# An attention and mixture-of-experts layer: four of sixteen tiles kept on chip and taken early by the shared expert

### What is the reference?

```python
# per core: x is 2048 x 1024; ca, sa, ga, cb, sb, gb come from silu(c) @ wmod
h = layernorm(x) * (1 + ca) + sa
x1 = x + ga * attention(h)                 # causal, 8 heads, 2 latent kv heads
h2 = layernorm(x1) * (1 + cb) + sb
shared = (silu(h2 @ W_shared_gate) * (h2 @ W_shared_up)) @ W_shared_down
probs = softmax(h2 @ W_g)                  # 8 experts, the best two of each token
routed = sum over a token's two experts of prob * expert(h2)   # hidden size 512
out = x1 + gb * (shared + routed)
```

### What does the change do?

Tiles 12, 13, 14 and 15 become the shared expert's third, fourth, sixth and seventh (`ORDER`, `KEPT`). Their x1 isn't stored and loaded again: the shared result is added to x1 where it lies (`xw`), and the sum is stored. Their transposed h2 isn't loaded and made again: the gate and up products read the router's copy (`xTr`, now four buffers, two of them in page 17). The columns of h2 and rows of the shared gate and up weights are taken in the router's order to fit. The routing steps `s_c` to `s_f` come one tile later. Of the weight loads, pages 20, 21 and 4 move from behind tile 4 to behind tile 7, page 17 from the attention stage to the same place, the rest start behind tile 9 in place of 8, and page 23 (down weights) comes last. Page 1 still waits for twelve transposes, which are now those of all loaded tiles.

```diff
-SLOT = {t: t % 4 if t < 12 else t % 2 for t in range(NT)}
-EARLIER = {t: [b for b in range(t) if SLOT[b] == SLOT[t]] for t in range(NT)}
-USES = [sum(SLOT[t] == k for t in range(NT)) for k in range(4)]
+ORDER = (0, 1, 12, 13, 2, 14, 15, 3, 4, 5, 6, 7, 8, 9, 10, 11)
+KEPT = tuple(t for t in range(NT) if ORDER[t] >= 12)
+LOADED = tuple(t for t in range(NT) if t not in KEPT)
+XT_NO = {t: sum(b <= t for b in LOADED) for t in range(NT)}
+XT_NO.update({t: len(LOADED) + t - NT + 1 for t in range(NT, NT + NR)})
+SLOT = {t: n % 4 if n < 8 else n % 2 for n, t in enumerate(LOADED)}
+EARLIER = {t: [b for b in LOADED if b < t and SLOT[b] == SLOT[t]] for t in LOADED}
+USES = [sum(SLOT[t] == k for t in LOADED) for k in range(4)]
...
-    if t + 1 < NT:
+    if t + 1 < NT and t + 1 in LOADED:
         s.append(("xt", t + 1))
     if t:
         s.append(("dn", t - 1))
-    if t + 3 < NT:
-        s.append(("lh", t + 3))
-    if 2 < t + 2 < 14:
-        s.append(("ly", t + 2))
-    if t in (13, 14):
-        s.append(("ly", t + 1))
+    if t in LOADED:
+        n = LOADED.index(t)
+        if n + 3 < len(LOADED):
+            s.append(("lh", LOADED[n + 3]))
+        if 0 < n < 8:
+            s.append(("ly", LOADED[n + 2]))
+        elif n in (9, 10):
+            s.append(("ly", LOADED[n + 1]))
...
-    f = with_weights(weave(f, prep_rows(2)), [("lwo", h) for h in range(8)] + loads((15, 16, 17), UPP) + loads((16, 17), LOW))
+    f = with_weights(weave(f, prep_rows(2)), [("lwo", h) for h in range(8)] + loads((15, 16), UPP) + loads((16, 17), LOW))
...
-    s += [("lh", 0), ("lh", 1), ("lh", 2), ("ly", 0), ("ly", 1), ("ly", 2)]
+    s += [("lh", t) for t in LOADED[:3]] + [("ly", t) for t in LOADED[:3]]
...
-    early = loads((20, 21, 22, 4, 5), UPP)
-    late = loads((7, 9, 10, 11, 18, 19, 8, 23, 1, 2, 3), UPP)
+    early = loads((22, 5), UPP)
+    kept = loads((20, 21, 4, 17), UPP)
+    late = loads((7, 9, 10, 11, 8, 18, 19, 1, 2, 3, 23), UPP)
     for t in range(NT):
         s += shared_tile(t)
         s += rest[t]
         if t == 4:
             s += [("s_a", 0), ("s_b", 0)] + early
-        if t == 5:
+        if t == 6:
             s += [("s_c", 0), ("s_d", 0)]
+        if t == 8:
+            s.append(("s_e", 0))
+        if t == 9:
+            s.append(("s_f", 0))
         if t == 7:
-            s.append(("s_e", 0))
-        if t == 8:
-            s.append(("s_f", 0))
-        if t >= 8:
+            s += kept
+        if t >= 9:
             s += late[:7]
             del late[:7]
-    s += [("gat", NT), ("gat", NT + 1), ("xt", NT), ("gat", NT + 2)]
+    s += late + [("gat", NT), ("gat", NT + 1), ("xt", NT), ("gat", NT + 2)]
...
-        xTr = [high("xTr%d" % k, [128, NDC, 128], BF16, 4, 2048 * k) for k in range(2)]
+        xTr = [high("xTr%d" % k, [128, NDC, 128], BF16, (4, 17)[k // 2], 2048 * (k % 2)) for k in range(4)]
...
                 def store_x1(i):
+                    if i >= 12:
+                        return
...
                 def store_y(t):
-                    k = SLOT[t]
+                    n = ORDER[t]
                     sync.wait_ge(v_y, 2 * (t + 1))
-                    sync.dma_start(out=dy[128 * t:128 * (t + 1), :], in_=y_rows[k]).then_inc(d_y[k], 16)
+                    if t in KEPT:
+                        sync.dma_start(out=dy[128 * n:128 * (n + 1), :], in_=xw[n % NX][:]).then_inc(d_x1[n % NX], 16)
+                    else:
+                        k = SLOT[t]
+                        sync.dma_start(out=dy[128 * n:128 * (n + 1), :], in_=y_rows[k]).then_inc(d_y[k], 16)
...
-                        gpsimd.wait_ge(p_xt, 12)
+                        gpsimd.wait_ge(p_xt, len(LOADED))
                     elif k in (2, 3):
                         gpsimd.wait_ge(d_y[k], 16 * USES[k])
                     elif k in (7, 9, 10, 11, 18, 19):
                         gpsimd.wait_ge(p_map, 1)
-                    elif k == 4:
-                        gpsimd.wait_ge(p_rt, NT)
+                    elif k in (4, 17):
+                        gpsimd.wait_ge(p_u, KEPT[1 if k == 4 else 3] + 1)
...
-                        src, done = (dwsg if e == E else dwgate[e])[rows, :], d_wm[0]
+                        src, done = wsg_k[k] if e == E else dwgate[e][rows, :], d_wm[0]
...
-                        m = pe.transpose(psb[4][:, 128 * dc:128 * (dc + 1)], rows[:, 128 * dc:128 * (dc + 1)], identb[:])
+                        cols = rows.rearrange("p (a k) -> p k a", k=8)[:, dc, :] if t < NT else rows[:, 128 * dc:128 * (dc + 1)]
...
+                def x_operand(t):
+                    return xTr[ORDER[t] % 4] if t in KEPT else xT[t % 2]
...
-                    pe.wait_ge(a_xt, t + 1)
+                    if t in KEPT:
+                        pe.wait_ge(v_xr, ORDER[t] + 1)
+                    else:
+                        pe.wait_ge(a_xt, XT_NO[t])
                     claim(0)
                     for dc in range(NDC):
-                        m = expert_mm(t, ps[0][:, :], xT[t % 2][:, dc, :], dc, dc == 0, dc == NDC - 1)
+                        m = expert_mm(t, ps[0][:, :], x_operand(t)[:, dc, :], dc, dc == 0, dc == NDC - 1)
...
-                            row = y_rows[SLOT[t]][:, cols]
+                            row = xw[ORDER[t] % NX][:, cols] if t in KEPT else y_rows[SLOT[t]][:, cols]
```

More of the change, by code:

```diff
@@ L571, in load_h2 @@
                     if EARLIER[t]:
-                        sync.wait_ge(p_xt, EARLIER[t][-1] + 1)
+                        sync.wait_ge(p_xt, XT_NO[EARLIER[t][-1]])
                     elif k < 2:
@@ L576, in load_h2 @@
                         sync.wait_ge(p_s, NU)
-                    sync.wait_ge(d_h2w[t % 2], 16 * (t // 2 + 1))
-                    sync.dma_start(out=h_rows[k], in_=d_h2[128 * t:128 * (t + 1), :]).then_inc(d_hg[k], 16)
+                    n = ORDER[t]
+                    sync.wait_ge(d_h2w[n % 2], 16 * (n // 2 + 1))
+                    sync.dma_start(out=h_rows[k], in_=d_h2[128 * n:128 * (n + 1), :]).then_inc(d_hg[k], 16)
                 def load_y(t):
@@ L587, in load_y @@
                         sync.wait_ge(p_pv, NU)
-                    sync.wait_ge(d_x1[t % NX], 16 * (t // NX + 1))
-                    sync.dma_start(out=y_rows[k], in_=dy[128 * t:128 * (t + 1), :]).then_inc(d_yl[k], 16)
+                    n = ORDER[t]
+                    sync.wait_ge(d_x1[n % NX], 16 * (n // NX + 1))
+                    sync.dma_start(out=y_rows[k], in_=dy[128 * n:128 * (n + 1), :]).then_inc(d_yl[k], 16)
                 def store_y(t):
-                    k = SLOT[t]
+                    n = ORDER[t]
                     sync.wait_ge(v_y, 2 * (t + 1))
-                    sync.dma_start(out=dy[128 * t:128 * (t + 1), :], in_=y_rows[k]).then_inc(d_y[k], 16)
+                    if t in KEPT:
[3 more added lines that the diff above has]
+                        sync.dma_start(out=dy[128 * n:128 * (n + 1), :], in_=y_rows[k]).then_inc(d_y[k], 16)
                 for item in SCHED:
@@ L656, in normalise1 @@
                                          ALU.mult, ALU.add).then_inc(g_n1, 1)
+                wsg_k = dwsg.ap().rearrange("(p k) n -> k p n", k=8)
+                wsu_k = dwsu.ap().rearrange("(p k) n -> k p n", k=8)
                 def weights(e, k):
@@ L693, in weights @@
                         gpsimd.wait_ge(v_kvb, 1)
-                    elif k == 17:
-                        gpsimd.wait_ge(p_mod, 2)
                     elif k in (20, 21):
@@ L702, in weights @@
                     if k < 8:
-                        src, done = (dwsg if e == E else dwgate[e])[rows, :], d_wm[0]
+                        src, done = wsg_k[k] if e == E else dwgate[e][rows, :], d_wm[0]
                     elif k < 16:
-                        src, done = (dwsu if e == E else dwup[e])[rows, :], d_wm[1]
+                        src, done = wsu_k[k - 8] if e == E else dwup[e][rows, :], d_wm[1]
                     else:
@@ L739, in gather @@
                             gpsimd.wait_ge(d_h2w[k], 16 * (NT // 2))
-                    gpsimd.wait_ge(p_xt, t - 1)
+                    gpsimd.wait_ge(p_xt, XT_NO[max(t - 2, NT - 1)])
                     gpsimd.indirect_dma_start(xg[:, t % 2, :], None, d_h2[:, :],
@@ L751, in add_routed @@
                             gpsimd.wait_ge(d_y[x], 16 * USES[x])
+                            gpsimd.wait_ge(d_x1[x], 16 * (NT // NX))
                     for dch in range(2):
@@ L982, in router @@
                     for dc in range(NDC):
-                        t = pe.matmul(ps[b][:, 0:8], xTr[i % 2][:, dc, :], wg_bf[:, dc, :],
+                        t = pe.matmul(ps[b][:, 0:8], xTr[i % 4][:, dc, :], wg_bf[:, dc, :],
                                       start=(dc == 0), stop=(dc == NDC - 1))
@@ L1023, in x_transpose @@
                     for dc in range(NDC):
-                        m = pe.transpose(psb[4][:, 128 * dc:128 * (dc + 1)], rows[:, 128 * dc:128 * (dc + 1)], identb[:])
```

(18 more changed lines are left out.)

### What did one profiled run look like?

One profiled execution on the slowest core, in us unless ns is written; L12 is line 12 of the kernel. 1 busy time (PEld: TensorE's weight loads), 2 busy tenths in 40 slices (PEclk: granted clock), 3 DMA queues, 4 the chain that ended last, 5 costly groups with the idle time before them and its releaser, 6 DMA issues.

```text
span 829.5 us, 14623 instructions; the slowest of 8 cores (809.9 to 829.5 us)
## 1 busy us (share of the span) xinstructions
PE 610.6 (74%) x4067; PEld 285.3 (34%) x4067; DVE 383.3 (46%) x590; ACT 321.0 (39%) x424; POOL 342.1 (41%) x404
## 2 busy tenths in 40 slices
PE   0323647668768878886788598647998899999991
PEld 0323222222222322332244254313544445545440
DVE  4243536557624586877187853211333333333331
ACT  0313224357557756776423223212333333333330
POOL 3000333503800042444203574111778767667664
PEclk9999857769869986989699799977999999999996
DMA  8996098966991197999958999991999988888886
GB/s 214 247 334 209 35 137 193 208 134 152 252 191 19 23 207 174 243 251 236 245 175 197 194 210 237 223 209 63 141 147 155 151 147 130 128 138 134 118 120 89
DMA packets 72617, 141.25 MB, mean 170 GB/s; under 512 B 9408, under 2 KB 36512, under 8 KB 72544
## 3 DMA queue, kind: packets, MB, share of 16 engines
q0 software_dynamic: 47040, 62.43, 53.3%
q1 hardware_dynamic: 24192, 77.61, 28.9%
q10 hardware_dynamic: 1312, 0.28, 0.2%
HBM read 130.57 MB, written 41.42 MB: 207 GB/s over the span
## 4 chain that ended last, share of the span: by engine, by line
PE 30%; DMA 30%; issue 15%; DVE 12%; ACT 6%; POOL 5%; ACTq 1%; DVEq 0%; POOLq 0%; SPq 0%
DMA y<-yb,idx_s 15%; DMA wq_in<-wq 4%; PE sp L929 4%; DMA xg<-h_rows,idx_g 4%; PE ps L950 4%; PE ps L886 3%; DMA xg<-h_rows 3%; PE sp L1031 3%; PE sp L1034 3%; DVE acc L1174 3%; POOL y L757 2%; DMA q_aug<-bbf 2%; ACT pT L1606 2%; PE ps L1031 2%; PE ps L963 1%
## 5 line engine op out<-in xcount | busy, mean ns | idle before, releaser
L1606 ACT ACTIVATE pT<-sp 128x1024 bf16<-128x1024 f32 (+3 forms) x160 | 139.3, 896 | 103.5 <-PE sp L929 49.6
L1034 PE MATMUL sp<-w,xT 128*128 x624 | 149.1, 382 | 1.7 <-ACT xT L1633 1.5
L757 POOL DMA_INDIRECT y<-yb,idx_s x78 | 123.1, 1578 | 63.1 <-DMA y<-yb,idx_s 41.3
L1633 ACT COPY xT<-ps 128x1024 bf16<-128x1024 bf16 x55 | 55.7, 1013 | 115.1 <-PE ps L1024 101.9
L1444 DVE TENSOR_TENSOR act_s<-sp,silu_s 128x512 bf16<-128x512 f32 x55 | 38.0, 691 | 131.5 <-PE sp L1034 96.6
L1462 DVE SCALAR_TENSOR_TENSOR yb<-ps,w_slot,gbv 128x512 f32<-128x512 f32 x78 | 58.6, 751 | 80.3 <-DMA y<-yb,idx_s 49.7
L929 PE MATMUL sp<-q_aug,k_aug 64*128 64x512 bf16 (+3 forms) x320 | 65.0, 401 | 36.0 <-DMA q_aug<-bbf 25.8
L1647 ACT ACTIVATE silu_s<-sp 128x512 bf16<-128x512 f32 x55 | 32.8, 597 | 149.0 <-PE sp L1034 97.8
L1034 PEld LDWEIGHTS sp<-w,xT 128*128 128x128 bf16 x624 | 59.5, 98 | 67.8 <-issue 13.6
L1034 PE MATMUL ps<-w,actT 128*128 x312 | 73.9, 379 | 1.7 <-ACT actT L1639 1.1
L639 POOL TENSOR_TENSOR st_l<-st_l,lane_c 128x4 f32<-128x4 f32 x4 | 5.1, 1276 | 148.9 <-DVE st_l L1227 148.9
(11 more groups left out here) (204 smaller groups left out, 885.2 us busy)
## 6 DMA issues: line engine op xcount, KB each, us to landing
wm<-wmod SPq DMA_DIRECT2D x48, 512.0 KB, 10.3
xr<-x SPq DMA_DIRECT2D x16, 512.0 KB, 18.5
w<-w_up POOLq DMA_DIRECT2D x64, 128.0 KB, 10.7
w<-w_down POOLq DMA_DIRECT2D x64, 128.0 KB, 13.9
xw<-x SPq DMA_DIRECT2D x16, 512.0 KB, 8.0
y<-xw SPq DMA_DIRECT2D x16, 512.0 KB, 7.6
w<-w_gate POOLq DMA_DIRECT2D x64, 128.0 KB, 6.4
yb<-y SPq DMA_DIRECT2D x10, 512.0 KB, 7.5
```

The lines of the kernel that those rows point to most:

```text
L757: gpsimd.indirect_dma_start(dy_half[:, :], bass.IndirectOffsetOnAxis(ap=idx_s[:, dch, r:r + 1], axis=0), yb[:, t % 2, cols], None, compute ...
L1034: m = pe.matmul(dst, lhsT, w_k[k][:].rearrange("p a b -> p (a b)")[:, bass.ds(place, 512)], start=start, stop=stop)
L1606: act.activation(pT[:, u % 4, :, 0:w], sp[u % 2][:, :, 0:w], ACT.Exp).then_inc(a_exp, 1)
L1633: act.copy(xT[t % 2][:].rearrange("p a b -> p (a b)"), psb[4]).then_inc(a_xt, 1)
```

### How fast was the old version?

| | |
|---|---|
| time, median of 3 | 831.27 us (830.79 to 837.34) |
| profiled execution | 831.07 us; slowest core's span 829.5 us |
| TensorE, VectorE, ScalarE, GpSimd busy | 74%, 46%, 39%, 41% of the span |
| shared expert and routing | from 401 us (first h2 load) to 564 us (first gather landed) |
| routed tiles | from 564 us to the end |

### Did it help?

New time over old: 1.0231, so slower.

The changed kernel takes 852.58 us (median of 4 runs, 847.59 to 856.65), the kernel before in the same comparison 832.17 us: a ratio of 1.0231, 95% interval 1.0174 to 1.0287. The forecast was 840 us, with a range of 823 to 851 us. Ratios and mean spans over several executions leave out those in which one die ran slower than the other or which took over 1.5% longer than the kernel's fastest: one of the changed kernel's four (856.65 us), and two of the four with half the memory for descriptors (870.94 and 875.38 us), the profiled one among them, of which only the four cores of the other die are read.

The account below looks back on a forecast made before the run. The prediction took the DMA engines to set the end where the change acts. The first gather was to come 16 - 4 - 3 = 9 us later and the end by as much: 840 us, range 823 to 851.

Parts of the forecast that it names:

- a load costs 1.0 us of the DMA engines' time: Software queue, 390 to 565 us: 1.0 us a weight load, so 16 loads moved into the full stretch cost 16 us.
- 4 us for a tile's loads and store: Behind the slot map: h2 and x1 traffic takes 4 us a tile; one tile more done before the map saves that.
- the 16 loads go late: Loads of pages 20, 21, 4 and 17 move into the full stretch, 16 us; two pages wait for shared sums.
- the saved traffic is worth nothing where it was saved: The 5.2 MB removed, 16 us of DMA time, belong to the third to seventh tiles, where VectorE paces and DMA has gaps.
- 7 us of credit: Taken off the loads' 16 us: 4 us for one tile more done at the slot map, about 3 us for early tiles.
- 3 us for four transposes and less contention in the early tiles: Shared expert's early tiles, ahead of the slot map: they lose four transposes and some contention, about 3 us.
- the wait of page 1 for the last transpose: Before the first gather: page 1 waits for the last transpose and keeps 16 loads and the gather back; no separate size.

### Why the direction was right and the time out of range

**The main cause.** The change issues 16 weight loads (pages 20, 21, 4 and 17) later, behind GpSimd's work on the slot map. They leave a stretch in which the DMA engines have room without them and join one in which these are full, and the first gather of the routed stage, issued behind them, lands some 16 us later. With the loads issued early again (to other pages, so that the routed results are not the layer's) and the rest of the change kept, the kernel takes 830.93 us, a ratio of 0.9966 to the kernel before; with the loads alone moved in the kernel before it takes 847.45 us, a ratio of 1.0159; the changed kernel has 1.0231. With the loads alone moved, the DMA engines' share from 460 to 480 us is 0.37 instead of 1.01, and from 520 to 540 us it is 1.07 instead of 1.06. Between the end of the slot map and the first gathered tile the 16 loads cost 82.7 - 66.5 = 16.2 us with the tiles kept and 86.4 - 69.8 = 16.6 us without.

**Right: a load costs 1.0 us of the DMA engines' time.** The prediction took 16 us for 16 loads from the software queue's share of the trace, and 4 us for a tile's loads and store. Measured from map to gather: 16.2 and 16.6 us for the loads, and 12.9 us for the two together where the forecast had 16 - 4 = 12. The tile is the less certain: 3.3 us (69.8 - 66.5) and 3.7 us (86.4 - 82.7), but 6.5 us (89.2 - 82.7) by the run with the routing steps alone moved. By the Trainium skill's figure for moving data (DMA: Bandwidth & Descriptors, on the path of GpSimd: bytes over 436 GB/s beside a fixed cost), the bytes of 16 loads that read 0.26 MB each would take some 10 us as an estimate; the measured 16 us decide.

**Right, though the reason given is not the only one: the 16 loads go late.** The prediction let them wait for the sums of the sixth and seventh tile, since those lie in two of the pages; VectorE had the seventh at 484.9 us. But with the loads alone moved in the kernel before, no sum lies there, and they still went out only at 485.86 us, right behind GpSimd's 13.16 us of work on the map. In the changed kernel too they follow that work without a pause, at 487.6 us. Whether the sums alone would have held them is not shown.

**Right: the saved traffic is worth nothing where it was saved.** The stores and loads that fall away belong to the shared expert's early tiles, which VectorE paces from 420 to 440 us (17.48 us of 20, 17.52 before; from 440 to 460 us it is 14.35 us, which the prediction counted as 17.5). The hardware queue moved 5.25 MB less. From 440 to 500 us the DMA engines were idle for 30 us, 4 us before; with the 16 loads back in that stretch they were still idle for 16 us, and that kernel is within 1% of the one before.

**Wrong: 7 us of credit that was not there.** The forecast added up to 9 us: 16 us for the loads, less 4 us for the tile that is done ahead of the slot map, less 3 us for four transposes and less contention in the early tiles. With the loads issued early and all the rest of the change in place, the credit alone should be left. But the first gather was in use 2.9 us later than in the kernel before (556.8 against 553.9 us, one execution each), not 7 us sooner, and the mean span of the cores was the same (823.6 against 823.8 us over four and seven executions).

In the sum's own terms, the map was to come 3 us sooner and came 4.7 us later (488.8 against 484.1 us, mean of the cores), so the gather came 12.9 + 4.7 = 17.6 us later, not 9. Of the 3 us from lighter early tiles nothing is to be seen: with the routing steps back in their old place the map was still done 1.0 us later than before. The rest (488.8 against 485.2 us) is the one tile more ahead of the map. That tile is DMA work saved behind the map, but it is also time ahead of it, and only the first was counted: with the routing steps one tile sooner the map came 3.6 us sooner and the way from the map to the gather was 6.5 us longer. Together the two sides leave a gain of 2.9 us at the gather where the sum had 4, and that is not clear of the scatter. Without any credit the sum would have given about 848 us, inside the range of 823 to 851 us; the changed kernel's 852.58 us lie above it.

**Not as forecast: page 1.** The prediction let the wait of page 1 for the last transpose hold back 16 loads and the gather. In the changed kernel it held nothing: the last of those transposes began at 535.90 us, and page 1's loads followed the ones ahead of them at 537.92 us without a pause. With the 16 loads early it did make GpSimd pause for 22 us, with the engines at 0.99 to 1.06 meanwhile, and that kernel was as quick as the one before.

**Not the cause: GpSimd's stall.** Among the loads behind the map GpSimd stands still for 27 us with no semaphore to wait for, and this stall stands in the chain that ended last. With half the memory for descriptors the stall came after 20 loads in place of 33 and the first gather was issued 18.5 us later; from map to gather it took 81.6 us against 82.2 on the same four cores.

**Open.** In the profiled executions the way from the first gathered tile to the end is 270.6 us on the mean of the cores, against 266.4 us before. In the run with the routing steps one tile sooner it is 264.6 us, with the loads as late as in the changed kernel. So these 4 us are not traced to anything, and may belong to single executions: the mean span of the kernel before was 820.2 us in the profiled one and up to 827.7 us in others. With half the memory for descriptors two cores took 295 us for this way, the other six 264 to 271 us; whether the memory did that is not shown. Nor was it tried whether the first gather lands late because the DMA engines are full or because 16 loads more stand ahead of it in the same queue: the move brings both.

### What carries over to other kernels?

Here saved bytes bought no time, because they were saved in a stretch in which the DMA engines had room. Read the engines' share by stretch first, and ask of each load that the change makes wait longer into which stretch it falls and what stands ahead of it in its engine's order. When a milestone moves by a tile, book both sides: what is then done ahead of it, and how much later it comes. An engine that stalls while it issues loads may stand in the chain with tens of microseconds and cost nothing that shows, when the DMA engines are full meanwhile: look at when the data land, not at when the transfer could be issued.

### What was not expected of the hardware?

After 33 loads issued in 17.5 us GpSimd stood still for 27.1 us with no wait for a semaphore in the profile; with half the memory for their descriptors it did so after 20 loads, for 20.4 us. A plain count of loads isn't the limit: the kernel before issued 36 loads from 488.3 to 509.2 us with one pause of 0.25 us that no semaphore explains and one of 1.60 us that one does. What frees the memory, and when, was not tried.

In a run of loads without a pause each instruction takes longer in the profile (0.54 us for the first of the 33, 0.80 us for the last), though one goes out every 0.53 us. Behind the stall it is 0.53 us again, but so it is in the kernel before after the pause of 0.25 us, where it had risen to 0.71 us; so the length of the instruction does not show how near a stall is.
